# The load of the router weights is issued before the first stage instead of after it

**Trace summary.** How to read it: one execution, slowest core, us unless ns; L and a number is a source line. 1 busy time by engine, 2 the same in 40 slices (tenths; PEclk the granted TensorE clock), 3 DMA queues, 4 the chain that set the end, 5 groups by cost and what they waited for, 6 DMA issues and landing times.

```text
span 2945.7 us, 30350 instructions; the slowest of 8 cores (2936.3 to 2945.7 us)
## 1 busy us (share of the span) xinstructions
PE 2554.4 (87%) x11344; PEld 1119.0 (38%) x11344; DVE 559.4 (19%) x699; ACT 626.8 (21%) x966; POOL 61.6 (2%) x80
## 2 busy tenths in 40 slices
PE   3665566566796978999999999999999999999999
PEld 1221332332242333444444444444444444444443
DVE  6012761753214100001001101100100100110001
ACT  2232233231110111211221121121122122112222
POOL 0000000000000010000000000000000000000000
PEclk9986555556796999999999999999999999999999
DMA  5220000005200019007007006006105204303011
GB/s 132 29 45 0 1 1 1 1 1 79 36 1 0 1 24 149 1 1 115 0 1 113 2 1 100 15 1 89 27 1 77 38 1 67 48 1 58 29 44 43
DMA packets 65621, 100.92 MB, mean 34 GB/s; under 512 B 4819, under 2 KB 40148, under 8 KB 65484
## 3 DMA queue, kind: packets, MB, share of 16 engines
q0 software_dynamic: 58080, 80.78, 18.3%
q1 hardware_dynamic: 7404, 18.20, 1.9%
HBM read 171.36 MB, written 8.39 MB: 61 GB/s over the span
## 4 chain that ended last, share of the span: by engine, by line
PE 84%; issue 6%; DVE 4%; DMA 3%; ACT 2%; another core or an unknown queue 0%; SPq 0%; DVEq 0%; POOL 0%; ACTq 0%; POOLq 0%
PE PF L1103 31%; PE PF L1084 29%; PE PF L992 4%; PE PF L967 4%; PE PBF L666 3%; PE PF L681 3%; PE PF L380 2%; DMA WE<-e2w 1%; PE PBF L909 1%; PE PF L623 1%; PE PF L555 1%; DVE H L956 1%; PE PF L887 1%; PE PF L696 1%; PE PF L933 1%
## 5 line engine op out<-in xcount | busy, mean ns | idle before, releaser
L1103 PE MATMUL PF<-WE,EHS 128*128 128x512 bf16 x4096 | 917.9, 380 | 29.8 <-DMA WE<-e2w 10.8
L1084 PE MATMUL PF<-XN,WE 128*128 128x512 bf16 x4096 | 892.2, 380 | 14.0 <-DMA WE<-e1w 14.0
L1091 ACT ACTIVATE EHS<-PF,c_eb1c 128x512 bf16<-128x512 f32 x512 | 351.7, 687 | 1348.6 <-PE PF L1084 1348.6
L1103 PEld LDWEIGHTS PF<-WE,EHS 128*128 128x128 bf16 x4096 | 389.8, 98 | 545.4 <-issue 100.4
L1084 PEld LDWEIGHTS PF<-XN,WE 128*128 128x128 bf16 x4096 | 400.7, 98 | 500.0 <-issue 19.8
L1121 DVE SCALAR_TENSOR_TENSOR S<-PF,WTM,S 128x1024 bf16<-128x1024 f32 x128 | 164.3, 1284 | 1687.9 <-PE PF L1103 1468.9
L666 PE MATMUL PBF<-c_idb,E 120*120 120x120 bf16 (+1 forms) x288 | 91.2, 317 | 52.7 <-DVE E L660 15.1
L967 PE MATMUL PF<-H,WF 128*128 128x512 bf16 x512 | 121.2, 402 | 6.9 <-ACT MID L974 6.9
L992 PE MATMUL PF<-WF,MID 128*128 128x512 bf16 x512 | 116.0, 380 | 3.9 <-ACT MID L974 3.9
L681 PE MATMUL PF<-PTS,VT 120*32 120x120 bf16 x272 | 70.9, 261 | 36.6 <-ACT UPIN L706 1.1
L666 PEld LDWEIGHTS PBF<-c_idb,E 120*120 120x120 bf16 (+1 forms) x288 | 48.8, 169 | 92.9 <-issue 90.7
(11 more groups left out here) (129 smaller groups left out, 971.1 us busy)
## 6 DMA issues: line engine op xcount, KB each, us to landing
WE<-e1w POOLq DMA_DIRECT2D x32, 1024.0 KB, 39.6
WE<-e2w POOLq DMA_DIRECT2D x32, 1024.0 KB, 19.9
XST<-x SPq DMA_DIRECT2D x16, 512.0 KB, 3.7
out<-OST SPq DMA_DIRECT2D x16, 512.0 KB, 2.7
WF<-f1w POOLq DMA_DIRECT2D x1, 4096.0 KB, 30.3
WF<-f2w POOLq DMA_DIRECT2D x1, 4096.0 KB, 54.2
WR<-r1w POOLq DMA_DIRECT2D x1, 2048.0 KB, 17.5
WDOWN<-dw POOLq DMA_DIRECT2D x1, 1024.0 KB, 17.9
```

Source lines behind the costliest of these rows:

```text
L1084: (lambda m=m, nt=nt, k=k, ps=ps, slot=slot: t_.matmul(ps[:, 0:512], WE13[slot][:, k, 128 * m: 128 * m + 128], XN3[:, k, 512 * nt: 512 * n ...
L1091: P.op("scalar", (lambda e=e, m=m, ps=ps: s_.activation(EHS3[:, m, 0:512], ps[:, 0:512], AF.Silu, bias=CS["eb1c"][:, 16 * e + m: 16 * e + ...
L1103: lambda k=k, h2=h2, tcl=tcl, e=e, PEx=PEx: t_.matmul(PEx[0:128, 512 * h2: 512 * h2 + 512], EHS3[:, k, 128 * tcl: 128 * tcl + 128], WE23[: ...
```

**Starting point.**

- time, median of 2 runs: 2955.12 us (2946.98 to 2963.25)
- profiled execution: 2947.25 us, span of the slowest core 2945.7 us
- PE busy: 2554.4 us (87%)
- DVE busy, ACT busy: 559.4 us (19%), 626.8 us (21%)
- span of the 8 cores, granted clock: 2936.3 to 2945.7 us, 0.895 to 0.899
- q0 (GpSimd's loads): 80.78 MB, 18.3% of 16 engines' span
- q1 (SyncE's loads and stores): 18.20 MB, 1.9%
- WDOWN<-dw, 1024 KB, issue to landing: 17.9 us
- WR<-r1w, 2048 KB, issue to landing: 17.5 us
- XST<-x, 512 KB each, issue to landing, median: 3.7 us

**Reference program.**

```python
xn = layernorm(x)                                   # x: (8, 2048, 1024)
attn = L0_attn_ref(xn, ...)   # down-projection, rmsnorm, two windowed attention
                              # branches, up-projection, residual, gelu FFN
# L0_ffn_ref(xn, ...): mixture of 8 experts over the same xn
logits = silu(t @ rw1 + rb1) @ rw2 + rb2            # t = xn as rows, rw1: (1024, 1024)
vals, idx = top_k(logits, 2)
w = softmax(where_top2(logits))                     # weight of each expert
eh = silu(einsum('td,edh->teh', t, ew1) + eb1)
eo = einsum('teh,ehd->ted', eh, ew2) + eb2
y = t + einsum('te,ted->td', w, eo)
out = x + attn + y
```

**Modification.** The two loads of the router weights are recorded right after the tiles WR1 and WR2 are allocated, before the first stage, and so stand in GpSimd's instruction stream directly behind the loads of WDOWN and FB2R. The tiles, their sizes and the router itself stay as they are.

```diff
@@ -261,6 +261,7 @@
     rWDOWN = Res("WD")
     wload(WDOWN[:, :].rearrange("p (k m) -> p k m", k=8),
           CN["dw"].ap().rearrange("(k p) m -> p k m", p=128), rWDOWN, "dwdn")
+    rWR1g, rWR2g = Res("WR1"), Res("WR2")
 
@@ -281,6 +282,10 @@
     WR1 = esB.enter_context(nc.sbuf_tensor("WR1", [128, 8 * 1024], BF16))
     WR2 = esB.enter_context(nc.sbuf_tensor("WR2", [128, 8 * 8], BF16))
+    wload(WR1[:, :].rearrange("p (k m) -> p k m", k=8),
+          CN["r1w"].ap().rearrange("(k p) m -> p k m", p=128), rWR1g, "dwr1")
+    wload(WR2[:, :].rearrange("p (k m) -> p k m", k=8),
+          CN["r2w"].ap().rearrange("(k p) m -> p k m", p=128), rWR2g, "dwr2")
     G1 = esB.enter_context(nc.sbuf_tensor("G1", [128, 8 * 2048], BF16))
@@ -367,11 +372,7 @@
         rPA, rPB, rPS, rPD = rPF[0], rPF[1], rPF[2], rPF[3]
-        rWR1, rWR2, rG1, rLOG = Res("WR1"), Res("WR2"), Res("G1"), Res("LOG")
-        wload(WR1[:, :].rearrange("p (k m) -> p k m", k=8),
-              CN["r1w"].ap().rearrange("(k p) m -> p k m", p=128), rWR1, "dwr1")
-        wload(WR2[:, :].rearrange("p (k m) -> p k m", k=8),
-              CN["r2w"].ap().rearrange("(k p) m -> p k m", p=128), rWR2, "dwr2")
+        rWR1, rWR2, rG1, rLOG = rWR1g, rWR2g, Res("G1"), Res("LOG")
         pbanks = [(PA, rPA), (PB, rPB)]
```

**After the run.** The kernel needs nearly the same time, 0.45% less.

The kernel takes 2937.49 us (median of 20 executions) against 2947.24 us for the kernel before (median of 19), 9.75 us less. The ratio is 0.9955 with a 95% interval of 0.9935 to 0.9975. In some executions of both kernels the cores of one die or of both were granted a lower clock and took longer; the medians include them, the ratio leaves them out.

A forecast was written before the change was run, and what follows sets the result against it. The prediction took the kernel as bound by TensorE, which stands still where the change acts. Its terms, -18.3 + 2 + 4 - 1 = -13.3 us, took 2955.1 to 2941.8 us; it predicted 2941 us, range 2928 to 2953.

The forecast's parts named there:

- The removed wait: In front of the first router matmul: with the weights already there, 104.46 - 86.11 = 18.3 us of waiting goes.
- All of it on the path, and nothing moves behind: Behind the router: the whole 18.3 us counts, since everything there is ordered after it; no later stage changes.
- The later start: Start of the first stage: small constants, whose landing starts ACT at 20.48 us, land later; estimated 2 us.
- The slowed x loads: First stage, during the 16 us or so of WR's service: four chunks each wait about 1 us longer, 4 us.
- catching up: First stage: it perhaps regains 1 us of the time lost to the later start and slower x loads.
- Expected give-back: First stage: what the early load costs it, + 2 + 4 - 1, in all 5 us.
- The free DMA share: First stage after its first 20 us: DMA used to 0.31 over 66 us, so 45 us free for 15.5 us of work.
- The named way to the other side: First stage: load interleaved with constants moves the start by 15.5 us, x loads lose 6 us; kernel ends at 2958 us.

**Why the prediction was right, and which terms were off.**

The main cause of the measured 9.75 us: requesting WR before the first stage takes 17.1 us of TensorE's wait away from in front of the router (18.78 to 1.67 us, mean of the cores), and the first stage gives 8.2 us of it back (its end moves from 83.96 to 92.12 us), nearly all of it because the small constants that start the stage land later (its first normalisation moves by 7.5 us). The sum of the two, 9.0 us, is what the router's start shows (102.74 to 93.79 us). When WR was requested behind the constants and x had eight buffers, neither the constants nor VectorE was held up, and the router started at 85.55 us, 17.2 us earlier.

- **The removed wait was right.** It was put at 18.3 us, from the end of the wait at 104.46 us back to where the load was issued at 86.11 us. Measured are 17.1 us as the mean of the cores, and 19.03 - 1.57 = 17.5 us between the two slowest cores.
- **All of it on the path, and nothing moves behind: right.** The span behind the first router matmul is 2838.6 us before and 2838.2 us after (means).
- **The later start was mis-sized.** The prediction gave 2 us, arguing that WR stands behind WDOWN and is mostly served after 20 us, when the constants are through. WDOWN did land in 19.1 us (17.9 before), but the constants were not through: from 20 to 25 us, 373 packets of WR and 372 small packets of constants went out in turns. c_qb landed 19.3 us after its issue instead of 11.5, and VectorE's first normalisation moved by 7.5 us (22.65 to 30.10). That the constants landed by 20.48 us before was read as their being done by then whatever stood in the other queue. But before, too, they went out in turns with WDOWN (290 and 288 packets from 15 to 17 us) and were done by then because WDOWN ran out (784 of their packets from 17 to 18 us).
- **The slowed x loads, put at 4 us less 1 us of catching up, hardly appeared in the change.** The waits for x after 20 us grew by 0.55 us (0.14 to 0.69). But the reason was not that x can bear the load. By the time the late constants let the stage begin, WR had nearly landed (34.8 us). With the load behind the constants, ACT began at 20 us as before and x waits of 8.55 us took their place; the first wait alone was 6.55 us on the slowest core. The term was too small for any form in which the two do meet: "about 1 us per chunk" left out that a chunk is wanted 3.7 us after its request and takes 3.7 us alone, and that a chunk requested while WR was being served landed only 10.1 us after its request (9.7 us with WR requested at 52 us). Nor was it enough to take c_qb off the start: with the bias scalings that need it moved away, VectorE began 10.7 us earlier than with the change and then waited 11.71 us for x (means), on the slowest core 10.98 us of it for chunk 4 alone. That chunk stood behind the other constants in SyncE's queue and was there at 36.66 us; the last of them had landed at 35.0 us.
- **The two errors partly cancelled.** Expected give-back 5 us, measured 8.2; expected time 2941 us, measured 2937.49. The time was counted down from 2955.1 us, the median of two executions of the kernel before, whose median over 19 is 2947.24. From there the prediction's -13.3 us would have given 2933.9 us. The medians moved by 9.75 us; the ratio 0.9955 stands for 13.3 us, and its interval of 0.9935 to 0.9975 holds both. That the forecast lies within 4 us of the measured time is therefore partly luck: a base 7.9 us too high against a gain 3.6 us too large. The range of 2928 to 2953 us was also wide enough to hold no change at all.
- **The free DMA share was the wrong measure.** The 45 us in which the DMA engines are free between 20 and 86 us are real, and WR fitted into them (their share rose from 0.31 to 0.55). They say that the bytes fit, not that nobody waits. WR requested at 52 us, in the middle of the stage, still cost 8.47 us of waits for x.
- **The named way to the other side, a start delayed by all of WR's work and x slowed on top, did not occur.** The start moved by 7.5 us, not by the load's whole 15.5 us, since the constants need only part of WR's packets to go by: with half of WR1 requested ahead the start moved by 5.9 us already.

What stays open: why the give-back comes out so alike (router at 93.8 to 94.4 us) for a load at 3, 22 or 52 us, though the first is paid through the constants and the other two through the waits for x (6.55 and 2.86 us, 6.07 and 2.27 us on the slowest cores). For the loads at 22 us the run with eight buffers shows that the missing slack is the condition of the give-back; no run derives its size of 8 us.

**What to carry to other kernels.**

Before moving a load under an earlier stage, look at how much earlier that stage's own loads are requested than they are needed, not at the free share of the DMA engines: with a slack of nothing (requested 3.7 us ahead, 3.7 us long) 8.5 us of the hidden wait came back as waits for x, and four more buffers, worth nothing by themselves (2948.94 against 2947.63 us), let the router start the whole 17.2 us earlier. Small constants that start a stage, and those that stand in front of its loads in the same queue, should have landed before a large load is put on another queue. Keeping clear of the constants was not enough by itself (router at 94.10 us with four buffers); eight buffers with the weights requested at the very start were not run.

**What the runs showed of the hardware that was not expected.**

- Two queues shared the DMA engines packet for packet and not byte for byte: 373 packets of 2 KB (0.75 MB) against 372 packets of constants (0.01 MB) in 5 us. A queue of tiny packets beside one of large ones got almost no bytes through.
- A queue that starts while another is already busy can stand still at first. With WR requested at 22.37 us and the next x chunk at 25.41 us (WR behind the constants, four buffers), the DMA view of 25 to 30 us of the slowest core shows no packet of x:

```profile
q0 software_dynamic: 288, 0.59, 96.0%
```

  In the kernel before, a chunk requested at 25.13 us had its first packets between 26.0 and 26.5 us, so this one could have begun at about 26.5 us (an estimate from the two requests); it began after 30.0 us. From 26.5 to 30 us 236 packets of WR went by, some 15 for each of the 16 engines, and from 31 to 32 us the two queues were near to taking turns (47 of WR, 39 of x). The length of the pause differed between the cores: on core 2, 54 packets of x had gone out by 30 us. With WR requested at 52 us it came again: a chunk was requested at 55.79 us, and from 56 to 60 us 255 packets of WR and none of x were sent. The same section of the Trainium skill's "DMA: Bandwidth & Descriptors" gives about 9 to 17 descriptors as a typical turn. If each packet that the profile counts is one descriptor, some 15 fit one such turn, while the strict one for one of WR and the constants does not, and no run here tells why the two differ.
